# Two-layer attention and experts kernel: first maxima on POOL's DMA queue, staged pieces one place earlier, other order ahead of the second attention

### What is the reference?

```python
x = L0_attn_x                                   # (4, 1024, 256), float32
x = x + LN(L0_attn(LN(x)))                      # 16 heads of 16; softmax; Wout; plus its own input
x = x + LN(L0_ffn(LN(x)))                       # 8 experts and 2 null experts, top 2, each x @ expert_w[e] + b
x = x + LN(L1_attn(LN(x)))                      # 16 heads of queries, one shared head of keys and values
x = x + LN(L1_ffn(LN(x)))                       # real(ifft(fft(x) @ w)) + bias, folded into one 256x256 product
```

### What was edited?

In the first attention the first maxima (and only those) are stored and loaded by DMAs that POOL issues, on semaphores of their own. SyncE stores pieces 4 and 5 in their stead, without waiting for the maxima. POOL takes the low part of piece 5 before it splits the first maxima. Products of direct rows and of pieces 3 to 7 stand one or two places earlier. Ahead of the second attention VectorE, not ScalarE and POOL, normalises and adds the last pair, takes half of the statistics earlier, and shares normalising and copying with ScalarE; keys are split by the same pair of instructions as queries; only queries 0 to 2 are made before the places, and 3 to 7 in places 0 to 4. The values of chunk 1 go to place 5, the folding products to places 6 to 9, and there are 7 extra products to fill in place of 14, one in the projection, and 5 new ones ahead of the last tile.

```diff
...
     PIECES = (("k", 0, 0), ("k", 0, 1), ("q", 0, 0), ("k", 1, 0), ("q", 1, 0), ("k", 1, 1), ("q", 0, 1), ("q", 1, 1))
     FIRST_DIRECT = 3
-    EARLY_LOWS = 5
+    EARLY_LOWS = 6
     WARM, WARM_BANK = 6, 7
...
         if r == -1:
-            self.store_piece(sp, 4)
-            self.store_piece(sp, 5)
             stacks.load_k(sp, m, 2)
             stacks.load_q(sp, m, 2)
...
-                self.load_max(sp, r, (1,) if (self.layer, r) == (1, -1) else (1, 0))
+                if not self.by_pool(r):
+                    self.store_max(sp, r)
+                    self.load_max(sp, r, (1,) if r == -1 else (1, 0))
+                else:
+                    self.hooks.sync_stored(sp, r)
             self.hooks.sync(sp, self, r)
+
+    def by_pool(self, r):
+
+        return self.layer == 0 and r == -1
+
+    def stored(self, r):
+
+        if self.by_pool(r):
+            return self.first_stored, 16
...
+        sp.dma_start(self.max_dram[par], self.max_parts[:, par, :, :].bitcast(F32)).then_inc(self.stored(r)[0], 16)
     def load_max(self, sp, r, sides):
...
+        sp.wait_ge(*self.stored(r))
+        loaded = self.first_loaded if self.by_pool(r) else self.max_loaded[par]
         for side in sides:
...
@@ -819,13 +833,15 @@
             if 0 <= r + 1 < self.halves:
                 par = (r + 1) % 2
                 if r + 1 >= 2:
...
+                    pool.wait_ge(*self.stored(r - 2))
                 pool.wait_ge(self.max_turned, r + 2)
                 new = self.turned[:, par, :]
                 high, low = (self.max_parts[:, par, i, :] for i in range(PARTS))
                 pool.tensor_tensor(high, new, m.zeros[:, :], ALU.add).then_inc(self.max_high, 1)
                 pool.wait_ge(self.max_high, r + 2)
                 pool.tensor_tensor(low, new, high.bitcast(F32), ALU.subtract).then_inc(self.max_split, 1)
+                if self.by_pool(r):
+                    self.store_max(pool, r)
             self.hooks.gpsimd(pool, self, r)
     def vector(self, dve):
...
             if i == 0:
-                pe.wait_ge(self.max_loaded[r % 2], self.MAX_LOADS * (r // 2 + 1))
+                if self.by_pool(r - 1):
+                    pe.wait_ge(self.first_loaded, self.MAX_LOADS)
+                else:
+                    pe.wait_ge(self.max_loaded[r % 2],
+                               self.MAX_LOADS * (r // 2 + 1 - (self.layer == 0 and r % 2 == 0)))
             if r == 0 and i == 0:
                 self.before.wait_free(pe)
             if r == 0 and i == 2:
...
-    DIRECT_AT = {1: 3, 2: 4, 3: 5}
-    ADD_AT = {2: (3,), 3: (4, 5)}
-    PIECE_AT = {0: 0, 1: 1, 2: 2, 4: 3, 5: 4, 6: 5, 7: 6, 9: 7}
+    DIRECT_AT = {0: 3, 1: 4, 2: 5}
+    ADD_AT = {1: (3,), 2: (4, 5)}
+    PIECE_AT = {0: 0, 1: 1, 2: 2, 3: 3, 4: 4, 5: 5, 6: 6, 7: 7}
     VALUES_AT = {8: (0, 1), 9: (2,), 10: (3,)}
...
+    def sync_stored(self, sp, r):
+
+        if r == -1:
+            self.projection.store_piece(sp, 4)
+            self.projection.store_piece(sp, 5)
+
     @staticmethod
...
                 self.projection.take_low(pool, n)
+                if n == self.projection.EARLY_LOWS:
+                    attention.load_max(pool, r, (1, 0))
         if not 2 <= r < 6:
             return
         pool.wait_ge(sig.experts_loaded, 16 * 2 * (r - 1))
...
         for p in self.periods():
             if self.has(p - 1):
-                take_rstd(1, self.y_stats, self.y_rstd, p)
+                take_rstd(1, self.y_stats, self.y_rstd, p, p < self.PAIRS)
             if self.has(p + 2):
                 bring(p + 2)
-            if self.has(p - 1):
+            if self.has(p - 1) and p < self.PAIRS:
                 pool.wait_ge(self.y_normal, p)
                 last = self.x_pair(p - 1)
                 pool.tensor_tensor(last, last, self.yn, ALU.add).then_inc(self.y_added, 1)
...
             if ahead:
                 self.x1_statistics(dve, p + 2)
+            if p == self.PAIRS - 1:
+                follow.statistics(dve, 1, (0, 1))
             if now:
                 add_experts(p, range(3, self.SETS))
                 dve.wait_ge(self.added, 4 * self.SETS * (p + 1))
                 ge(dve, self.y_rstd, p)
                 self.statistics(dve, 1, self.y[p % 2], self.y_stats)
+        self.last_pair(dve)
+
+    def last_pair(self, dve):
+
+        p = self.PAIRS - 1
+        dve.wait_ge(self.y_rstd, self.PAIRS)
+        dve.wait_ge(self.y_added, p)
+        self.dve_chain.then(self.centre(dve, 1, self.yn, self.y[p % 2]))
+        last = self.x_pair(p)
+        dve.tensor_tensor(last, last, self.yn, ALU.add).then_inc(self.y_added, 1)
...
-    Q_BANK, V_BANK = 4, 7
+    Q_BANK, V_BANKS = 4, (1, 4)
     UNITS = HPS * OWN_TILES
-    EARLY_UNITS = 4
-    FIRST_UNITS = 6
+    FIRST_UNITS = 3
+    ROWS_ORDER = (("k", 0), ("q", 0), ("q", 1), ("k", 1)) + tuple(("q", n) for n in range(2, UNITS))
+    DVE_TILES, WARM_BANK = 2, 2
...
+            pe.wait_ge(self.xt_half, 1)
+
     def sync(self, sp, attention):
         m, sig = self.m, self.sig
         sp.wait_ge(attention.out_done, attention.halves)
         sp.dma_start(m.wq1.rearrange("p c h n -> p c (h n)"), chunked(self.io["wq1"])).then_inc(self.wq_loaded, 16)
+        sp.wait_ge(self.rows.done, self.rows_to("k", 1))
         for side in range(2):
...
     def wait_loaded(self, pe, r, pair, t):
...
-            if pair == t == 0:
-                pe.wait_ge(self.k_low, CHUNKS)
+            pe.wait_ge(self.rows.done, max(self.rows_to("q", pair * OWN_TILES + t), self.rows_to("k", 1)))
     def wait_values(self, pe):
...
-        pe.wait_ge(self.xt_copied, c + 1)
+        self.wait_xt(pe, c)
+        if c == 1:
+            pe.wait_ge(self.rows.done, self.rows_to("q", 6))
         for t in tiles:
             for k in range(KC):
-                ins = pe.matmul(self.m.psum[:, self.V_BANK, t * DH:(t + 1) * DH],
+                ins = pe.matmul(self.m.psum[:, self.V_BANKS[c], t * DH:(t + 1) * DH],
                                 self.m.xt1[c][:, k, t * P:(t + 1) * P], self.m.wv1[:, k, :], start=(k == 0),
                                 stop=(k == KC - 1))
...
+    def statistics(self, dve, c, tiles):
+        m = self.m
+        dve.wait_ge(self.experts.y_added, (c * CHUNK + tiles[-1] + 1) // 2)
+        for t in tiles:
...
+        if tiles[-1] == CHUNK - 1:
+            ins.then_inc(self.stats_ready, 1)
...
+        pool.tensor_tensor(m.rstd1[:, tiles], m.var1[:, tiles], m.minus_half[:, :], ALU.pow).then_inc(
+            self.rstd_ready, 1)
+        pool.wait_ge(self.rstd_ready, 2 * c + 1)
...
+    def normalise(self, act, c, tiles):
+        m = self.m
+        act.wait_ge(self.rstd_ready, 2 * c + 2)
+        for t in tiles:
...
+    def centre(self, dve, c, tiles):
+        m = self.m
+        dve.wait_ge(self.rstd_ready, 2 * c + 1)
...
+        ins.then_inc(self.centred, 1)
...
     def vector(self, dve):
-        self.key_low(dve, 0)
-        self.add_queries(dve, 0)
-        self.statistics(dve, 1)
-        self.add_queries(dve, 1)
-        self.add_queries(dve, 2)
-        self.add_queries(dve, 3)
-        self.add_queries(dve, 4)
-        self.key_low(dve, 1)
-        self.add_queries(dve, 5)
+        self.statistics(dve, 1, (2, 3))
+        self.centre(dve, 1, range(self.DVE_TILES))
+        self.add_rows(dve, "k", 0)
+        self.add_rows(dve, "q", 0)
+        dve.wait_ge(self.xt_full, CHUNKS)
+        dve.tensor_copy(self.m.xt1[1][:, 1, :], self.m.psum[:, self.xt_bank(1) + 1, :]).then_inc(self.xt_half, 1)
+        self.add_rows(dve, "q", 1)
+        self.add_rows(dve, "k", 1)
...
+        if c == 0:
+            act.copy(self.m.xt1[c], self.m.psum[:, bank:bank + KC, :]).then_inc(self.xt_copied, 1)
+        else:
+            act.copy(self.m.xt1[c][:, 0, :], self.m.psum[:, bank, :]).then_inc(self.xt_copied, 1)
...
     def scalar(self, act):
-        for n in range(self.EARLY_UNITS):
-            self.take_signed(act, n)
-            if n == 1:
-                self.copy_values(act, 0)
-                self.normalise(act, 1)
+        self.normalise(act, 1, range(self.DVE_TILES, CHUNK))
+        self.take_signed(act, "q", 0)
+        self.take_signed(act, "q", 1)
+        self.copy_values(act, 0)
         self.copy_xt(act, 1)
-        self.take_signed(act, self.EARLY_UNITS)
-        self.key_high(act, 1)
-        for n in range(self.EARLY_UNITS + 1, self.FIRST_UNITS):
-            self.take_signed(act, n)
+        self.take_signed(act, "k", 1)
+        self.take_signed(act, "q", 2)
...
     def keys(self, pe, c):
         m = self.m
-        pe.wait_ge(self.xt_copied, c + 1)
+        self.wait_xt(pe, c)
         for k in range(KC):
             ins = pe.matmul(m.psum[0:m.k_cols, self.k_bank(c), :], m.wk1[:, k, :], m.xt1[c][:, k, :], start=(k == 0),
                             stop=(k == KC - 1))
-        ins.then_inc(self.k_full, 1)
+        ins.then_inc(self.rows.full, 1)
...
     def tensor(self, pe):
-        for n in range(self.EARLY_UNITS):
```

(111 more changed lines are left out.)

66 lines of the change are left out of this document (33 added, 33 removed).

### What does the profiler show before the change?

One profiled execution on the slowest core, in us unless ns is written; L12 is line 12 of the kernel. 1 busy time (PEld: TensorE's weight loads), 2 busy tenths in 40 slices (PEclk: granted clock), 3 DMA queues, 4 the chain that ended last, 5 costly groups with the idle time before them and its releaser, 6 DMA issues.

```text
span 472.3 us, 6211 instructions; the slowest of 8 cores (462.2 to 472.3 us)
## 1 busy us (share of the span) xinstructions
PE 423.9 (90%) x2248; PEld 214.2 (45%) x2248; DVE 339.7 (72%) x549; ACT 262.0 (55%) x505; POOL 87.2 (18%) x159
## 2 busy tenths in 40 slices
PE   7798997999989999999999898988999989999972
PEld 3564742333333343334437686764366433333321
DVE  5657885698989898985444776865788788995343
ACT  3532374577787877776762243136301577777850
POOL 7222310000122130400230324133000000101111
PEclk9877998699999999999989998999999999999995
DMA  7105235703230101030002000000000000000000
GB/s 178 27 27 134 67 96 105 182 2 94 62 114 4 47 6 45 14 104 6 0 1 79 0 2 1 0 1 2 0 0 6 0 6 0 6 1 6 12 24 11
DMA packets 16675, 17.37 MB, mean 37 GB/s; under 512 B 6122, under 2 KB 12804, under 8 KB 16644
## 3 DMA queue, kind: packets, MB, share of 16 engines
q1 hardware_dynamic: 16420, 16.89, 13.9%
q10 hardware_dynamic: 224, 0.07, 0.1%
HBM read 12.48 MB, written 4.33 MB: 36 GB/s over the span
## 4 chain that ended last, share of the span: by engine, by line
PE 64%; DVE 13%; ACT 11%; DMA 4%; issue 4%; POOL 2%; SPq 1%; ACTq 0%; POOLq 0%; DVEq 0%
PE psum L922 17%; PE psum L946 15%; ACT scratch L878 8%; PE psum L588 5%; DVE minus_max L838 5%; PE psum L900 5%; PE psum L1255 2%; PE psum L1256 2%; PE psum L1257 2%; PE psum L674 2%; PE psum L1211 2%; DMA k_rows<-staging 1%; PE psum L913 1%; PE psum L1899 1%; DMA x_res<-in_x 1%
## 5 line engine op out<-in xcount | busy, mean ns | idle before, releaser
L838 DVE TENSOR_REDUCE minus_max<-psum 128x1 f32<-128x1024 f32 x192 | 225.8, 1219 | 44.1 <-PE psum L900 43.4
L878 ACT ACTIVATE scratch<-psum 128x512 f32<-128x512 f32 x384 | 199.4, 607 | 70.1 <-PE psum L946 69.9
L922 PE MATMUL psum<-scratch,v_blocks 128*32 128x512 f32 x768 | 105.8, 623 | 2.6 <-ACT scratch L888 1.1
L946 PE MATMUL psum<-q_stack,k_stack 50*128 50x512 f32 x256 | 92.9, 464 | 10.5 <-ACT scratch L878 8.8
L900 PE MATMUL psum<-k_stack,q_stack 48*128 48x512 f32 x256 | 94.2, 483 | 6.6 <-DVE k_stack L107 3.8
L946 PEld LDWEIGHTS psum<-q_stack,k_stack 50*128 50x128 f32 x256 | 41.7, 191 | 81.0 <-ACT scratch L878 62.1
L900 PEld LDWEIGHTS psum<-k_stack,q_stack 48*128 48x128 f32 x256 | 41.0, 197 | 13.4 <-issue 7.5
L946 PE MATMUL psum<-k_stack 50*128 50x512 f32 x128 | 42.9, 452 | 4.5 <-ACT scratch L878 3.3
L900 PE MATMUL psum<-k_stack 48*128 48x512 f32 x128 | 43.1, 453 | 1.6 <-DVE k_stack L1698 1.1
L826 POOL TENSOR_TENSOR max_parts<-turned,zeros 128x32 fp32r<-128x32 f32 x12 | 3.0, 253 | 192.0 <-DVE turned L843 192.0
L1532 DVE SCALAR_TENSOR_TENSOR scratch<-psum,nb_t,scratch 128x256 f32<-128x256 f32 x64 | 27.0, 478 | 11.4 <-PE psum L1257 4.7
(11 more groups left out here) (183 smaller groups left out, 447.7 us busy)
## 6 DMA issues: line engine op xcount, KB each, us to landing
expert_raw<-in_expert_w SPq DMA_DIRECT2D x8, 256.0 KB, 3.0
q_stack<-q_rows SPq DMA_DIRECT2D x14, 128.0 KB, 3.5
k_stack<-k_rows SPq DMA_DIRECT2D x6, 256.0 KB, 4.6
q_rows<-staging SPq DMA_DIRECT2D x6, 256.0 KB
x_res<-in_x SPq DMA_DIRECT2D x4, 256.0 KB, 4.8
k_rows<-staging SPq DMA_DIRECT2D x4, 256.0 KB
q_stack<-q_rows SPq DMA_DIRECT2D x14, 64.0 KB, 2.9
scratch<-in_wq SPq DMA_DIRECT2D x1, 896.0 KB, 4.7
```

Of the source, the lines that this page charges most:

```text
L838: dve.tensor_reduce(m.minus_max[:, par, unit:unit + 1], m.psum[:, bank:bank + 2, :], AX.XY, ALU.max, negate=True).then_inc(self.item_done, 1)
L878: act.activation(self.probs[s % self.P_SLOTS][:, h, :], m.psum[:, self.st_bank(r, i)[0], :], ACT.Exp, scale=SCALE).then_inc(self.exp_done, 1)
L922: ins = pe.matmul(m.psum[h * VW:(h + 1) * VW, self.PV_BANK, :], self.values(r, s, h), self.probs[s % self.P_SLOTS][:, h, :], start=(s == 0 ...
L946: pe.matmul(m.psum[:, bank, :], self.keys(rows, r, h // 2, slice(s * P, (s + 1) * P)), self.queries(rows, r, h // 2, slice(0, HQ)), start= ...
```

### How long did it take before?

| | |
|---|---|
| median of 3 runs | 471.55 us (468.75 to 471.92) |
| profiled execution, its own time | 474.09 us |
| span of its slowest core (core 2) | 472.3 us |
| spans of the 8 cores | 462.2 to 472.3 us |
| mean granted TensorE clock | 0.948 (core 2) to 0.976 (cores 3 and 6) |
| busy: PE, DVE, ACT, POOL | 423.9 (90%), 339.7 (72%), 262.0 (55%), 87.2 (18%) us |
| chain that ended last | PE 64%, DVE 13%, ACT 11%, DMA 4%, issue 4%, POOL 2% |

### Did it help?

Change in run time: -1.1%.

The changed kernel takes 466.09 us (median of 6 runs) against 470.62 us for the kernel before beside it: ratio 0.9891, 95% interval 0.9854 to 0.9929, so 3.3 to 6.9 us less. The forecast was 464.3 us, 7.2 less than 471.5. One of the six runs (480.6 us) and a few of those measured later fell in a slower state of the chip, in which the cores of one die show a lower clock; ratios leave such runs out.

The account below looks back on a forecast made before the run. The prediction took TensorE to bound the kernel almost everywhere, with the change acting where it waits or works ahead of an attention. Its sum was 471.5 - 3 - 4.2, about 464.3 us, range 458.5 to 470.5.

Parts of the forecast that it names:

- The term of 4.2 us for the second attention: Ahead of the second attention: chain 6.7 us shorter, places 5.7 us longer for three queries, 3.2 back from fewer filling products.
- The term of 3 us for the first attention: First attention: half 2's loads some 5 us sooner, ending TensorE's 2.55 us wait and part of the slow clock, about 3 us.
- way to the other side: POOL's store and loads land late, first exponential waits some 4 us, clock falls, second attention's places grow; ends near 473 us.
- The 0 to 1 us for the five products before the last tile: Five products before the last tile stand in idle time; given 0 to 1 us, counted as nothing in the sum.

### Why was the prediction right in direction and range, and where it missed?

**The main cause.** The gain comes from the shorter way into the second attention. With only the parts from the last expert pair on, the kernel took 466.71 us, ratio 0.9871 to before (0.9797 to 0.9945); with only the part in the first attention it took 471.93 us, ratio 1.0001 (0.9972 to 1.003); both together give 466.09 us, 0.9891 (0.9854 to 0.9929). From the last expert product to the last transposed maxima each core took 115.1 to 115.2 us before and 109.6 or 111.3 after (113.5 in one core), 4.3 us less on the mean.

**The term of 4.2 us for the second attention: right as a net, in part by luck.** The forecast took 6.7 us off the chain ahead of the second attention, added 2.5 us for more work in its places (0 to 10, the stretch before its first exponential), and so gave it 4.2 us. In core 2 of the profiles the stretch is 3.9 us shorter. It is 5.6 us shorter in cores without a slow stretch of clock in the places. Inside, the forecast had the last pair's normalisation to the first unit of maxima at 9.5 us instead of 16.2 and it came out at 11.2, so that part was 1.7 us too good (5.0 won, not 6.7). Between the last expert product and that normalisation 1.7 us were won that the forecast had left out: it took 6.3 us while ScalarE had to finish splitting keys first, and 4.6 with VectorE. The places were forecast 2.5 us longer and became 2.8 us longer (34.5 to 37.3), but 1.7 of it is a slow clock that the forecast had not; the work itself grew by 1.1. So 5.0 + 1.7 - 2.8 makes the 3.9: four misses of 1.4 to 1.7 us, two each way, nearly cancel.

**The term of 3 us for the first attention: wrong, it is nothing.** The forecast said that loads of keys and queries for half 2 would come 5 us sooner and the 2.55 us wait for them would go. That happened: in core 2 they are issued 6.1 us sooner (63.37 against 69.47), and no core waits for them any more. But the sum put the round of the first maxima through device memory at no cost. The forecast said that a wait there could eat some of the 3 us, and had it in full only as a way to the other side. In every core TensorE now waits for the maxima, 2.9 to 6.2 us, and the granted clock falls behind that wait as it did behind the old one: core 0 shows 0.51, nearly all at 1.2 GHz, in 65 to 80 us, and core 2 0.80. That way to the other side was to end near 473 us; its wait and its slow clock came, but the kernel before already had a wait of 0.7 to 3.2 us in every core with a slow clock behind it, and so the time hardly moved. The first scores start at 61.9 us on the mean instead of 60.6, although the maxima are transposed 3.7 us sooner (46.7 against 50.4). One wait was exchanged for another, and the experts began only 0.4 us sooner on the mean, less than two profiles of the same first attention differ by (243.0 and 241.8 us). A further wait that the forecast did not name came on top: 1.2 to 1.9 us in every core for the queries of an earlier load, at 44 to 50 us. It lies ahead of the wait for the maxima and only shortens that one, so here it costs nothing; it would once the maxima are in time. By the Trainium skill, TensorE: Matmul & The Clock Gate, section What's actually happening, how busy the engine has been recently sets this clock; the traces agree, at 1.00 over 65 to 80 us in core 0 of a kernel without the wait and 0.51 behind it in the same core of the changed one.

**What proves it.** With the first maxima's store taken out of the changed kernel, and the four loads reading other stored numbers of the same size, only one core shows a wait for them (0.9 us). The first scores started at 58.3 us, the experts began at 236.8 instead of 242.6, core 0 held a clock of 1.00 in 65 to 80 us, and the kernel took 460.5 us, ratio 0.9748 (0.9697 to 0.98). So 5.6 us by the medians, nearly twice the 3 forecast, lie in the first attention if the maxima come in time; the slow store in their round through device memory takes all of it.

**Why the maxima come late.** In core 2 before, the maxima's store took 4.9 us from its issue to that of the loads; issued 3.4 us sooner, through POOL's queue, it took 7.3. That is not POOL's queue by itself: with SyncE issuing the same transfers in the changed kernel the store landed after 6.5 to 7.1 us, and the kernel took 466.54 us. Nor is it the stores of pieces 4 and 5: held back until the maxima had landed, they left the maxima's store at 7.0 to 7.5 us and the kernel at 467.22.

What the maxima's store follows is piece 3's store, two transfers of 256 KB that SyncE issues just ahead. In the 24 cores of the three kernels in which SyncE issues the maxima (the kernel before, the one with only the parts from the last pair on, the changed one with SyncE), the loads of the maxima began 11.0 to 11.9 us after the issue of piece 3's store, whether the maxima's own store was issued 4.4 or 6.9 us behind it. Issued less than 5 us behind, it took 6.5 to 7.1 us to the loads; issued over 6.4 us behind, 4.3 to 5.0. Through POOL's queue the loads began 10.3 to 11.2 us after piece 3's store in all 32 cores of four kernels. And piece 3's store was not issued sooner by the change: at 46.67 us before and at 46.51 after in core 2 (45.1 and 44.6 on the mean of the cores), behind the same loads of queries. So an earlier issue of the maxima could not bring them in sooner. In core 2 of the changed kernel, 28 of the 32 packets of the maxima's store had started by 52 us, and the last four only after 55.5. With the later stores held, the DMA share of core 0 is 0.13, the work of two engines of 16, in the last microseconds before the store lands (53 to 55 us). That the maxima wait there behind piece 3's data is what all these traces point to; no run moved piece 3's store alone, so it is not shown by trial.

For the loads the cause is shown: the last one took 5.14 us in core 2 with the stores of pieces 4 and 5 under way, and 1.82 in core 0 with them held. By the Trainium skill, DMA: Bandwidth & Descriptors, section Anatomy of one DMA — SWDGE (gpsimd) path, a transfer of 32 KB would take about 2.1 us, an estimate from its fit of 2.0 us plus the bytes at 436 GB/s. The 1.82 us of an undisturbed 4 KB load is near its fixed cost; the 7.04 us of the store is far from the estimate.

**Why holding the stores did not pay.** With the stores of pieces 4 and 5 held, the wait for the maxima fell to 0.7 us or less in seven cores, but four cores waited 1.4 to 2.9 us for half 2 again. That is not all of it: in three of the other cores neither wait is over 0.7 us and the clock fell to 0.50 there all the same; the experts began no sooner (242.4 us on the mean of the four cores without the wait, 242.2 with it). Why the clock fell behind waits of 0.3 to 0.7 us is open.

**The 0 to 1 us for the five products before the last tile.** From the last transposed maxima to the end core 2 took 44.2 us before and 43.6 after, which lies within the 0 to 1 us; the last tile's product took 2.09 us in both, so the clock was not kept at its higher level for it. The sum counted nothing for it.

### What carries over to other kernels?

When a transfer is taken off one engine's queue and issued sooner, ask what is still moving at that moment: of 3.4 us of an earlier start 2.4 were lost, as the store took 7.3 us instead of 4.9. Compare several cores: if the landing keeps its distance from an earlier transfer and not from its own issue, the earlier transfer is the one to move. When one of two waits in a row is removed, cost the other with its transfers' times under the new load, and count the clock behind it: here the first scores came 3.6 us sooner without the wait, and another 2.2 us were won behind them. A part judged worthless by the time (ratio 1.0001) can still have 5.6 us behind the next wait, so take that wait out in an experiment before dropping it.

### What did the runs show of the hardware that was not expected?

- A store of 32 KB took 6.8 to 7.5 us through POOL's queue, when two stores of 256 KB had been issued some 3 us before it on SyncE's queue, whether or not more big stores followed. Through either queue the loads that wait for it began 10.3 to 11.9 us after the issue of those two, in 56 cores of seven kernels. A 4 KB load took 1.8 us with nothing big beside it and up to 5.1 with.
- The clock fell to 0.50 for 5 us and more in three cores whose waits for transfers just before were only 0.3 to 0.7 us (the changed kernel with the stores of pieces 4 and 5 held). A wait of 1.2 to 1.9 us at 44 to 50 us had 0.72 to 0.76 behind it in five cores of the changed kernel.
- Spreading sixteen small products over four places made the kernel slower than leaving them in one (0.9924 against 0.9891, intervals overlapping): bunched, they left TensorE no wait for VectorE in the places (14.98 of 15 us busy, 14.1 to 14.3 when spread).
- After sixteen products of 16 columns in a row, with TensorE recorded as busy for 3.98 of 4 us, the clock fell for 3 to 4 us in four of the eight cores (0.76 and 0.81 in two windows of 4 us of core 2) and not in the others, for a loss of 1.7 us. The cause was not found.
